# Attention projections of the second group and of the next layer spread over two PSUM banks, the widened q copied straight from PSUM, and the next layer's first tile formed in halves

## The chip, the cores and the metric

The kernel runs on all 8 cores of one Trainium2 chip, each with 16 of the 128 graphs of 64 nodes, worked on as 8 units of two graphs. The cores do not talk to each other. The metric is the device time in microseconds (us) of the slowest core. A profile is one execution of the program, recorded on every core; unless said otherwise a row is from core 7, the slowest.

## The reference

The input is `x` (128 graphs, 64 nodes, 128 features) and a weighted adjacency `adj`. Four layers follow each other, each as `x = layernorm(x + layer(x, adj))`. The change touches the second (attention) and third (an edge MLP with a norm inside):

```python
# second layer: attention over all pairs of nodes (i, j)
h_self = x @ W_self_w + W_self_b
h_nb   = x @ W_nb_w + W_nb_b
pre    = (h_self @ A1_i)[:, :, None, :] + (h_nb @ A1_j)[:, None, :, :] + A1_b
scores = relu(pre) @ A2_w + A2_b
attn   = softmax(where(adj == 0, -1e9, scores))
out    = relu(h_self + attn @ h_nb)

# third layer: an MLP on every pair, normalised, then summed with weights adj
hi, hj = x @ W1[:H], x @ W1[H:]
y      = layernorm(relu(hi[:, :, None] + hj[:, None] + b1) @ W2 + b2)
out    = sum_j adj[i, j] * y[i, j]
```

The first layer has the same form of pair MLP (two rounds of it), the fourth is a normalised graph convolution. All is in fp32.

## The kernel before

Every engine has a queue written out by hand, in `block.tensor` (PE), `block.vector` (DVE), `block.scalar` (ACT), `block.gpsimd` (POOL) and `block.sync` (SP, which only starts transfers). An instruction runs when those ahead of it on its engine have run and the semaphore counts that it waits for are reached; so a wait also holds whatever is queued behind it.

**Attention (`l1`).** The 8 units are handled as two groups, g = 0 and 1, of 4 units (512 columns). For each group five steps of projection run: step 0 transposes the normed nodes `xs1`, steps 1 to 4 multiply by a weight and give `hs`, `hn`, `p1` and `q1` (`l1_lin_pe` on PE, `l1_lin_act` copies each out on ACT). All five use one PSUM bank, `proj` (the first half of `side`), so each waits until ACT has emptied the bank. `l1_widen_q` then copies `q1` a second time, into half g of the PSUM tensor `q_wide` (the same memory as `wide[0]`), where DVE reads it.

The group's 64 x 64 pairs are 16 tiles of 2048 columns. A tile is formed by DVE (`l1_form`, 11 tiles of group 0 and 10 of group 1, as max(p, q)) or by POOL (`l1_pool_form`, 5 and 6 tiles, into one of two buffers `pool_tile`, with a relu by ACT, `l1_relu`, behind it). PE takes the tiles by position 0 to 15 and adds their scores up in a bank (`l1_score`); POOL's tiles are at positions 4, 6, 9, 12, 14 of group 0 and 1, 3, 6, 8, 11, 13 of group 1. POOL reuses a buffer once the tile before the last one has been scored. DVE's tiles go to four slots of `pairs`, in the order of `FORM_ORDER`, and a slot is free once the tile four places earlier has been used.

When the scores of a group are complete, DVE masks and shifts them (`l1_top`, `l1_cut`), ACT takes the exponential (`l1_exp`), DVE sums (`l1_total`), POOL divides (`l1_weigh`), PE transposes the weights (`turn_weights`, into the bank `misc`), ACT copies them (`copy_blocks`), PE multiplies (`l1_combine`), DVE adds and takes statistics (`l1_take`, `norm_var`), ACT takes the root (`norm_std`) and writes the normed nodes (`stage`). `l1_neighbours_pe` and `l1_neighbours_act` move `hn` into another layout through `wide[1]`. POOL prepares masks with two additions of 512 columns (`l1_mask`, L793 and L797) per group, in its queue behind that group's tiles.

**Third layer (`l2`).** Its projections have three steps per group (`l2_lin_pe`, `l2_lin_act`), again in `proj`: the transpose, `p2` and `q2` (they overwrite `p1` and `q1`). 32 tiles follow. DVE forms a tile (`l2_form`, L908) and ACT (`l2_relu`, L919) or, from tile 2 on for even tiles, DVE itself (`l2_clip_dve`, L913) applies the relu. PE multiplies a tile in two halves, h = 0 into `wide[0]` and h = 1 into `wide[1]` (`l2_product`, L934, four matmul instructions each). ACT squares each half into `pool_tile` (`l2_square`, L941), which frees the half of `wide`: product (tile, h) waits for the square before the last, `2 * tile + h - 1`. PE then adds up the squares (`l2_mean`, L953). In PE's queue a tile is: product h = 0, mean of the tile before, product h = 1.

The end of attention's group 1 is woven into these tiles. The positions 14 and 15 of its scores are left for tiles 0 and 1 (`LATE_POS`). ACT's queue inside the tile loop, which matters below, reads:

```python
l2_square(act, tile, 0)
...
if tile == 8:
    norm_std(act, 1, 1)
...
l2_square(act, tile, 1)
```

and DVE has `l1_take(v, 1, sums_b)` and `norm_var(v, 1, 1)` behind `l2_form` of tile 11. `norm_std` waits for `norm_var`, that for `l1_take`, and that for PE's `l1_combine(pe, 1, sums_b)`.

Of the kernel before, what the change touches and what calls it, by code (L numbers as in the profile page):

```python
# [29 lines left out]
NG = 2  # L30
GU = NU // NG
CH = 512
# [43 lines left out]
              + [("l2", 0), ("l1", 1, EARLY), ("l2", 1), ("l1", 1, EARLY + 1)]  # L76
              + [("l2", tile) for tile in range(2, NG * TILES)])
# [50 lines left out]
def program(nc, out, x_nodes, x_feats, adj_cross, adj_diag, adj_nodes_d, adj_rows_d,  # L128
# [12 lines left out]
    with ctx:  # L141
# [526 lines left out]
        def lin_mul(pe, s, mat, src, count):  # L668
            pe.wait_ge(s["lin_out"], count)
            nc.tensor.matmul(proj[:, :], w[:, mat, :], src, start=True, stop=True).then_inc(s["lin_filled"], 1)  # L670
# [12 lines left out]
        def l1_lin_act(act, g, j):  # L683
            act.wait_ge(l1["lin_filled"], 5 * g + j + 1)
            if j == 2:
                after(act, l1["n_filled"], g)
            if j == 0:
                m = nc.scalar.copy(flat_xt(xt1, g), proj[:, :])
            elif j == 4:
                m = nc.scalar.mul(q1[:, g, :], proj[:, :], -1.0)  # L690
            else:
                dst, bias = ((hs[:, g, :], C_BSELF), (hn[:, :], C_BNB), (p1[:, g, :], C_A1B))[j - 1]
                m = nc.scalar.activation(dst, proj[:, :], ACT.Identity, bias=cols[:, bias:bias + 1])
            m.then_inc(l1["lin_out"], 1)

        def l1_widen_q(act, g):

            act.wait_ge(l1["lin_out"], 5 * (g + 1))
            if g == 0:
                act.wait_ge(near["maxed"], 8 * NEAR_L0 - 1)  # L700
            nc.scalar.copy(q_wide[:, g * CH:(g + 1) * CH], q1[:, g, :]).then_inc(l1["q_out"], 1)  # L701
# [183 lines left out]
        def l2_lin_pe(pe, g, j):  # L885
            if j == 0:
                pe.wait_ge(l1["lin_out"], 5 * NG)
                lin_turn(pe, l2, xs2, g, 3 * g)
            else:
                lin_mul(pe, l2, (W1A, W1B)[j - 1], flat_xt(xt2, g), 3 * g + j)  # L890

        def l2_lin_act(act, g, j):
            act.wait_ge(l2["lin_filled"], 3 * g + j + 1)
            if j == 0:
                m = nc.scalar.copy(flat_xt(xt2, g), proj[:, :])
            elif j == 1:
                m = nc.scalar.activation(p2[:, g, :], proj[:, :], ACT.Identity, bias=cols[:, C_B1:C_B1 + 1])
            else:
                m = nc.scalar.copy(q2[:, g, :], proj[:, :])
            m.then_inc(l2["lin_out"], 1)  # L900

        def l2_form(v, g, t):
            tile = TILES * g + t
            if t == 0:
                v.wait_ge(l2["lin_out"], 3 * g + 3)
            form_slot_free(v, "l2", tile)
            a, c = tile_in(p2, q2, g, t)
            nc.vector.tensor_tensor(tile_out(forms[:, form_slot("l2", tile), :]), a, c, ALU.add).then_inc(l2["formed"], 1)  # L908

        def l2_clip_dve(v, tile):  # L910
            v.wait_ge(l2["formed"], tile + 1)
            slot = forms[:, form_slot("l2", tile), :]
            nc.vector.tensor_scalar(slot, slot, 0.0, None, ALU.max) \  # L913
                .then_inc(l2["clipped"], 1)

        def l2_relu(act, tile):
            act.wait_ge(l2["formed"], tile + 1)
            slot = forms[:, form_slot("l2", tile), :]
            nc.scalar.activation(slot, slot, ACT.Relu).then_inc(l2["relued"], 1)  # L919

        def l2_product(pe, tile, h):

            by_dve = sum(t <= tile for t in CLIPPED_BY_DVE)
            if h == 0 and tile in CLIPPED_BY_DVE:
                pe.wait_ge(l2["clipped"], by_dve)
            elif h == 0:
                pe.wait_ge(l2["relued"], tile + 1 - by_dve)
# [249 lines left out]
        def _(v):  # L1177
# [50 lines left out]
            for form in FORM_ORDER[DVE_TILES[0] + EARLY:]:  # L1228
# [60 lines left out]
        def _(act):  # L1289
# [36 lines left out]
            l1_widen_q(act, 0)  # L1326
# [36 lines left out]
            for tile in range(NG * TILES):  # L1363
# [4 lines left out]
                if tile == 2:  # L1368
                    l1_exp(act, 1)
                if tile == 5:  # L1370
# [61 lines left out]
        def _(pe):  # L1432
# [22 lines left out]
            lin_at = (7, 9, 10, 12, 14)  # L1455
            for pos in range(TILES):
# [8 lines left out]
                if pos in lin_at:  # L1465
                    l1_lin_pe(pe, 1, lin_at.index(pos))
                if pos == 5:
                    l1_neighbours_pe(pe, 0)
            pe.wait_ge(near["r_out"], NEAR_L0)
            pe.wait_ge(l1["c_out"], 1)  # L1470
            l1_score_c(pe, 1)
            for pos in range(LATE_POS[0]):
# [5 lines left out]
                if 8 <= pos < 11:  # L1478
                    l2_lin_pe(pe, 0, pos - 8)
# [115 lines left out]
```

## Time and profile before

| what | value |
|---|---|
| median of 3 runs | 508.04 us (507.26 to 508.74) |
| the profiled execution | 508.06 us |
| its span on core 7, first to last instruction | 506.3 us |
| spans of cores 0 to 7 | 503.7, 505.1, 503.6, 503.4, 502.9, 504.6, 500.9, 506.3 us |
| mean granted TensorE clock, cores 0 to 7 | 0.982, 0.979, 0.980, 0.981, 0.980, 0.975, 0.980, 0.981 |
| busy share of core 7's span | PE 92%, DVE 81%, ACT 45%, POOL 39% |

The time is that of the slowest core and some 1.8 us longer than its span. Attention's tiles run from about 182 to 243 us, those of the third layer from 243 to 409 us. In the profile a busy share is an average over stages that are bound by different engines, so the stage around the change has to be read by itself.

### The profile page before, as it was taken

To read this page: it belongs to the slowest core of one execution; us is meant where nothing else is said; L and a number is where in the kernel's file an instruction comes from. 1 tells how busy PE (TensorE), PEld (TensorE's weight loads), DVE (VectorE), ACT (ScalarE), POOL (GpSimd) and SP (SyncE) were. 2 spreads that over 40 slices of the span, in tenths; PEclk is the share of its full clock that TensorE was granted. 3 is DMA by queue.
4 is the path that set the end of the run, shared out by engine and by line. 5 is a ranking of instruction groups with operands and counts; after the bars stand their busy time and mean duration, and the time that the engine had idled before them with its cause. 6 is when DMAs were issued, how large, how long until landed. Compare 5 with 4: busy or idle time off the path is not lost.

```text
span 506.3 us, 7230 instructions; the slowest of 8 cores (500.9 to 506.3 us)
## 1 busy us (share of the span) xinstructions
PE 463.6 (92%) x2666; PEld 169.2 (33%) x2666; DVE 408.2 (81%) x414; ACT 227.5 (45%) x421; POOL 195.5 (39%) x301
## 2 busy tenths in 40 slices
PE   2898999999999989869899999999999998999983
PEld 1233333333333323222233433333433323333332
DVE  5699999999999899698979654778554369999986
ACT  2013322232223426667667486766766533222323
POOL 1344677444654269797102000001014015556441
PEclk9999999999999999989999999999999999999995
DMA  4720000000000000000000000000000000000001
GB/s 105 229 78 12 10 9 10 13 12 9 9 16 9 1 1 1 1 0 2 0 1 1 0 1 0 0 1 0 1 1 8 9 4 13 8 10 11 9 0 41
DMA packets 12490, 8.19 MB, mean 16 GB/s; under 512 B 10272, under 2 KB 11168, under 8 KB 12456
## 3 DMA queue, kind: packets, MB, share of 16 engines
q1 hardware_dynamic: 11672, 6.20, 4.4%
q0 software_dynamic: 352, 1.08, 0.7%
q10 hardware_dynamic: 432, 0.46, 0.4%
q8 instruction: 21, 0.34, 0.3%
q14 instruction: 13, 0.11, 0.1%
HBM read 4.85 MB, written 0.52 MB: 11 GB/s over the span
## 4 chain that ended last, share of the span: by engine, by line
PE 69%; DVE 15%; issue 7%; ACT 5%; POOL 2%; DMA 2%; ACTq 0%; POOLq 0%; DVEq 0%
PE wide L934 20%; PE wide L342 14%; PE sums_b L355 13%; DVE pairs L485 8%; PE side L953 3%; PE sums_b L953 3%; DVE pairs L731 3%; PE misc L280 2%; PE side L670 2%; PE side L759 2%; DMA rows<-in_row_pack 1%; POOL pool_tile L742 1%; PE misc L370 1%; ACT pool_tile L941 1%; ACT pairs L919 1%
## 5 line engine op out<-in xcount | busy, mean ns | idle before, releaser
L485 DVE TENSOR_TENSOR pairs<-wide,c_neg 128x1024 f32<-128x1024 f32 x186 | 219.4, 1218 | 21.7 <-PE wide L342 20.5
L342 PE MATMUL wide<-spread,sel 128*128 128x512 bf16 x372 | 114.0, 391 | 12.9 <-DVE pairs L485 7.9
L934 PE MATMUL wide<-pairs,w 128*128 128x512 f32 x256 | 121.4, 609 | 2.3 <-ACT pool_tile L941 1.9
L908 DVE TENSOR_TENSOR pairs<-p,q 128x2048 f32<-128x2048 f32 x32 | 73.2, 2291 | 40.1 <-PE wide L934 29.3
L355 PE MATMUL sums_b<-pairs,windows 128*32 128x512 f32 x768 | 102.9, 609 | 0.5 <-DVE pairs L485 0.3
L941 ACT ACTIVATE pool_tile<-wide,cols 128x1024 f32<-128x1024 f32 x64 | 71.0, 1115 | 46.1 <-PE wide L934 45.7
L934 PEld LDWEIGHTS wide<-pairs,w 128*128 128x128 f32 x256 | 45.7, 190 | 71.0 <-issue 65.7
L342 PEld LDWEIGHTS wide<-spread,sel 128*128 128x128 bf16 x372 | 25.2, 98 | 110.2 <-DVE pairs L485 77.1
L508 POOL TENSOR_TENSOR a_full<-a_sb,rows 128x128 f32<-128x128 f32 x23 | 14.4, 625 | 89.5 <-ACT a_sb L418 89.4
L731 DVE TENSOR_TENSOR pairs<-p,wide 128x2048 f32<-128x2048 f32 x19 | 42.3, 2276 | 4.1 <-ACT wide L701 4.1
L742 POOL TENSOR_TENSOR pool_tile<-p,q 128x2048 f32<-128x2048 f32 x11 | 39.6, 3621 | 7.5 <-PE sums_b L759 3.7
L443 ACT ACTIVATE r_sb<-sums_b,block_of 128x128 f32<-128x128 f32 x92 | 26.3, 369 | 32.2 <-PE sums_b L355 32.2
L418 ACT COPY a_sb<-misc 128x128 f32<-128x128 f32 x24 | 6.4, 265 | 66.6 <-PE misc L280 53.8
L976 POOL TENSOR_TENSOR weights<-inv_rows,adj_rows 128x512 f32<-128x512 f32 x2 | 2.6, 1292 | 86.1 <-DVE inv_rows L970 86.1
L919 ACT ACTIVATE pairs<-pairs 128x2048 f32<-128x2048 f32 x17 | 32.3, 1902 | 3.4 <-DVE pairs L908 3.4
L520 POOL TENSOR_TENSOR r_half<-r_sb 128x256 f32<-128x256 f32 x23 | 16.8, 732 | 37.1 <-ACT r_sb L443 37.1
L355 PEld LDWEIGHTS sums_b<-pairs,windows 128*32 128x32 f32 x768 | 15.6, 108 | 41.5 <-issue 30.9
L548 POOL TENSOR_TENSOR x<-f_sums,o_sb 128x128 f32<-128x128 f32 x22 | 10.1, 458 | 36.5 <-ACT o_sb L455 35.9
L455 ACT COPY o_sb<-misc 128x128 f32<-128x128 f32 x22 | 5.9, 266 | 38.8 <-PE misc L377 38.8
L450 ACT COPY rt_sb<-misc 128x128 f32<-128x128 f32 x24 | 6.4, 265 | 36.4 <-PE misc L372 36.3
L747 ACT ACTIVATE pool_tile<-pool_tile 128x2048 f32<-128x2048 f32 x11 | 21.0, 1908 | 3.7 <-POOL pool_tile L742 3.6
L913 DVE TENSOR_SCALAR pairs<-pairs 128x2048 f32<-128x2048 f32 x15 | 19.1, 1275 | 0.5
(188 smaller groups left out, 514.6 us busy)
## 6 DMA issues: line engine op xcount, KB each, us to landing
spread<-parts SPq DMA_DIRECT2D x142, 16.0 KB
w<-in_mats SPq DMA_DIRECT2D x1, 768.0 KB, 8.9
rows<-in_row_pack SPq DMA_DIRECT2D x1, 640.0 KB, 7.9
adj_rows<-in_adj_rows_d POOLq DMA_DIRECT2D x1, 512.0 KB, 5.9
adj_loops<-in_adj_diag POOLq DMA_DIRECT2D x1, 512.0 KB, 6.6
x<-in_x_nodes SPq DMA_DIRECT2D x1, 512.0 KB, 8.4
x_t<-in_x_feats SPq DMA_DIRECT2D x1, 384.0 KB, 8.1
adj_blocks<-in_adj_cross SPq DMA_DIRECT2D x1, 320.0 KB, 5.7
```

The costliest lines, as they stand in the source:

```text
L342: m = nc.tensor.matmul(near_bank(s, k, b)[:, h * CH:(h + 1) * CH], sel[:, 2 * b + h, :], spread[:, s % 2, k * CH:(k + 1) * CH], start=True ...
L355: m = nc.tensor.matmul(near_sums[32 * q:32 * q + 32, :], windows[:, s % 4, q, 32 * k:32 * k + 32], pairs[:, pairs_slot(s, k), q * CH:(q + ...
L443: m = nc.scalar.activation(r_sb[:, e, :], near_sums[:, e * D:(e + 1) * D], ACT.Copy, scale=block_of[:, e:e + 1])
L485: nc.vector.tensor_tensor(pairs[:, pairs_slot(s, k), b * 2 * CH:(b + 1) * 2 * CH].rearrange("p (i d) -> p i d", d=D), near_bank(s, k, b)[: ...
L731: nc.vector.tensor_tensor(tile_out(forms[:, form_slot("l1", g, n), :]), a, c, ALU.max).then_inc(l1["formed"], 1)
L742: nc.gpsimd.tensor_tensor(tile_out(pool_tile[:, m % 2, :]), a, c, ALU.subtract).then_inc(l1["pooled"], 1)
L747: nc.scalar.activation(pool_tile[:, m % 2, :], pool_tile[:, m % 2, :], ACT.Relu).then_inc(l1["relued"], 1)
L908: nc.vector.tensor_tensor(tile_out(forms[:, form_slot("l2", tile), :]), a, c, ALU.add).then_inc(l2["formed"], 1)
L919: nc.scalar.activation(slot, slot, ACT.Relu).then_inc(l2["relued"], 1)
L934: m = nc.tensor.matmul(wide[h][:, c * CH:(c + 1) * CH], w[:, W2C, :], forms[:, form_slot("l2", tile), (2 * h + c) * CH:(2 * h + c + 1) * C ...
L941: nc.scalar.activation(squares[:, tile % 2, h, :], wide[h][:, :], ACT.Square, bias=cols[:, C_B2C:C_B2C + 1]) \
L953: m = nc.tensor.matmul(scores[g][32 * q:32 * q + 32, :], window_mean[:, 31 - t:63 - t], squares[:, tile % 2, q // 2, (q % 2) * CH:(q % 2 + ...
```

## The change

It has five parts.

1. Group 1's projections in attention use two banks: steps 2 and 4 (`hn`, `q1`) go to `misc`, the others to `proj`. They stand at positions 7, 8, 8, 9, 9 in PE's queue instead of 7, 9, 10, 12, 14, and wait only for what they read and for their own bank. ACT does steps 2, 3 and 4 ahead of the relu of POOL's last tile.
2. For group 1 ACT writes `q_wide` directly from `misc`, ahead of `q1`; the separate copy is gone.
3. The third layer's `q2` goes through `misc`, so its matmul follows that of `p2` at once; for group 0 both stand at position 9 (they were at 9 and 10).
4. `FORM_ORDER` has the third layer's tile 1 ahead of the first late attention tile, and tile 2 ahead of the second; PE scores these late tiles behind tiles 1 and 2 instead of 0 and 1. What follows for group 1 is a tile later as well: top, cut and total, exponential, transpose, copy, and `l1_combine` (tile 8 instead of 7). `l1_take` and `norm_var` (tile 11 of DVE) and `norm_std` (tile 8 of ACT) stay.
5. The third layer's tile 0 is formed and relued in two halves of 1024 columns, and each product waits for its own half.

```diff
@@ FORM_ORDER
-              + [("l2", 0), ("l1", 1, EARLY), ("l2", 1), ("l1", 1, EARLY + 1)]
-              + [("l2", tile) for tile in range(2, NG * TILES)])
+              + [("l2", 0), ("l2", 1), ("l1", 1, EARLY), ("l2", 2), ("l1", 1, EARLY + 1)]
+              + [("l2", tile) for tile in range(3, NG * TILES)])
@@ projections
+        def l1_lin_bank(g, j):
+            return misc[:, :] if g == 1 and j in (2, 4) else proj
@@ l1_lin_pe
-                lin_mul(pe, l1, mat, src, 5 * g + j)
+                before = (j if g == 0 else (0, 1, 1, 2, 3)[j])
+                lin_mul(pe, l1, mat, src, 5 * g + before, l1_lin_bank(g, j))
@@ l1_lin_act
             elif j == 4:
-                m = nc.scalar.mul(q1[:, g, :], proj[:, :], -1.0)
+                if g == 1:
+                    nc.scalar.mul(q_wide[:, g * CH:(g + 1) * CH], bank, -1.0).then_inc(l1["q_out"], 1)
+                m = nc.scalar.mul(q1[:, g, :], bank, -1.0)
@@ l2_lin_pe
-                lin_mul(pe, l2, (W1A, W1B)[j - 1], flat_xt(xt2, g), 3 * g + j)
+                lin_mul(pe, l2, (W1A, W1B)[j - 1], flat_xt(xt2, g), 3 * g + 1, (proj, misc[:, :])[j - 1])
@@ l2_form
-            nc.vector.tensor_tensor(tile_out(forms[:, form_slot("l2", tile), :]), a, c, ALU.add).then_inc(l2["formed"], 1)
+            out_of = tile_out(forms[:, form_slot("l2", tile), :])
+            for rows_of in (slice(0, 16), slice(16, 32)) if tile == 0 else (slice(0, 32),):
+                nc.vector.tensor_tensor(out_of[:, rows_of], a[:, rows_of], c[:, rows_of], ALU.add) \
+                    .then_inc(l2["formed"], 1)
@@ l2_relu
+            if tile == 0:
+                act.wait_ge(l2["formed"], 1)
+                nc.scalar.activation(slot[:, 0:2 * CH], slot[:, 0:2 * CH], ACT.Relu).then_inc(l2["relued"], 1)
+                act.wait_ge(l2["formed"], 2)
+                nc.scalar.activation(slot[:, 2 * CH:4 * CH], slot[:, 2 * CH:4 * CH], ACT.Relu).then_inc(l2["relued"], 1)
@@ block.vector
-                if tile == 3:
+                if tile == 4:
                     l1_top(v, 1)
                     l1_cut(v, 1)
-                if tile == 5:
+                if tile == 6:
                     l1_total(v, 1)
                 if tile == 11:
                     l1_take(v, 1, sums_b)
@@ block.scalar
             l1_lin_act(act, 1, 1)
+            l1_lin_act(act, 1, 2)
             l1_relu(act, 0, 3)
-            l1_lin_act(act, 1, 2)
-            l1_relu(act, 0, 4)
             l1_lin_act(act, 1, 3)
             l1_lin_act(act, 1, 4)
-            l1_widen_q(act, 1)
+            l1_relu(act, 0, 4)
...
-                if tile == 2:
+                if tile == 3:
                     l1_exp(act, 1)
-                if tile == 5:
+                if tile == 6:
                     copy_blocks(act, l1, 1, misc)
                 if tile == 8:
                     norm_std(act, 1, 1)
@@ block.tensor
-            lin_at = (7, 9, 10, 12, 14)
+            lin_at = (7, 8, 8, 9, 9)
...
-            pe.wait_ge(l1["c_out"], 1)
+            pe.wait_ge(l1["q_out"], 2)
             l1_score_c(pe, 1)
...
-                if tile < len(LATE_POS):
-                    l1_score(pe, 1, LATE_POS[tile])
-                if tile == 5:
+                if 1 <= tile < 1 + len(LATE_POS):
+                    l1_score(pe, 1, LATE_POS[tile - 1])
+                if tile == 6:
                     turn_weights(pe, l1, 1, misc)
-                if tile == 7:
+                if tile == 8:
                     pe.wait_ge(l1["cut"], 2)
                     l1_combine(pe, 1, sums_b)
```

## Rows read from the trace of the kernel before

**Rows 1.** The page of the profile, its head.
```profile
span 506.3 us, 7230 instructions; the slowest of 8 cores (500.9 to 506.3 us)
```

**Rows 2.** Timeline of DVE (start us, us, instruction, idle before and its releaser).
```profile
194.69 13.26 DVE L731 TENSOR_TENSOR pairs<-p,wide 128x2048 f32<-128x2048 f32 x6
212.02 2.29 DVE L731 TENSOR_TENSOR pairs<-p,wide 128x2048 f32<-128x2048 f32 x1 [4.07 <-ACT wide L701]
...
238.68 2.48 DVE L908 TENSOR_TENSOR pairs<-p,q 128x2048 f32<-128x2048 f32 x1 [0.72 <-ACT q L899]
241.08 3.37 DVE L731 TENSOR_TENSOR pairs<-p,q 128x2048 f32<-128x2048 f32 x1
```

**Rows 3.** Timeline of POOL, 197 to 242 us.
```profile
198.62 7.20 POOL L742 TENSOR_TENSOR pool_tile<-p,q 128x2048 f32<-128x2048 f32 x2 [0.76 <-PE side L759]
205.78 1.29 POOL L793 TENSOR_TENSOR score_add<-mask,c_score 128x512 f32<-128x512 f32 x1
...
211.45 7.20 POOL L742 TENSOR_TENSOR pool_tile<-p,q 128x2048 f32<-128x2048 f32 x2 [3.02 <-ACT q L690]
...
237.73 1.28 POOL L793 TENSOR_TENSOR score_add<-mask,c_score 128x512 f32<-128x512 f32 x1
239.09 3.21 POOL L797 TENSOR_TENSOR score_add<-score_add,fill 128x512 f32<-128x512 f32 x1
```

**Rows 4.** Timeline of PE, from the third layer's first projection to its tile 2.
```profile
233.21 0.63 PE L665 MATMUL side<-ident,xs 128*128 128x128 f32 x4 [1.03 <-ACT xs L656]
...
243.16 3.70 PE L934 MATMUL wide<-pairs,w 128*128 128x512 f32 x8 [0.39 <-ACT pairs L919]
...
249.75 2.40 PE L934 MATMUL wide<-pairs,w 128*128 128x512 f32 x4 [1.89 <-ACT pool_tile L941]
...
257.13 1.98 PE L934 MATMUL wide<-pairs,w 128*128 128x512 f32 x4
```

**Rows 5.** Timeline of PE, transpose and positions 8 to 10.
```profile
199.30 0.66 PE L665 MATMUL side<-ident,xs 128*128 128x128 f32 x4
199.88 1.06 PE L759 MATMUL side<-pairs,window_a 128*32 128x512 f32 x8
200.76 1.04 PE L759 MATMUL side<-pool_tile,window_a 128*32 128x512 f32 x8
201.74 1.12 PE L670 MATMUL side<-xt,w 128*128 128x512 f32 x2
202.79 1.07 PE L759 MATMUL side<-pairs,window_a 128*32 128x512 f32 x8
```

**Rows 6.** Timeline of ACT, the first copy of group 1's projections.
```profile
199.99 0.59 ACT L688 COPY xt<-side 128x512 f32<-128x512 f32 x1
```

**Rows 7.** Timeline of ACT, relu of tile 1 and the squares of tile 0.
```profile
246.69 1.91 ACT L919 ACTIVATE pairs<-pairs 128x2048 f32<-128x2048 f32 x1 [2.68 <-DVE pairs L908]
248.50 2.10 ACT L941 ACTIVATE pool_tile<-wide,cols 128x1024 f32<-128x1024 f32 x2
```

**Rows 8.** Timeline of PE on core 0, tile 1, whose clock stayed.
```profile
248.82 1.96 PE L934 MATMUL wide<-pairs,w 128*128 128x512 f32 x4 [1.89 <-ACT pool_tile L941]
```

**Rows 9.** Busy time and granted clock (fourth number) of PE, core 7.
```profile
249.70:256.00 6.30, 6.25 (x16) 0.73 0.00 0
```

**Rows 10.** Timeline of PE, the longest wait in the last stage's tiles.
```profile
419.93 0.60 PE L342 MATMUL wide<-spread,sel 128*128 128x512 bf16 x2 [1.29 <-DVE pairs L485]
```

**Rows 11.** Timeline of PE: start of the combine, then tile 8's first product.
```profile
285.91 0.44 PE L868 MATMUL sums_b<-n_full,w_blocks 128*64 128x128 f32 x4
...
288.97 1.88 PE L934 MATMUL wide<-pairs,w 128*128 128x512 f32 x4
```

**Rows 12.** Timeline of DVE: group 1's norm statistics.
```profile
290.80 0.38 DVE L630 BATCH_NORM_AGGREGATE mean_var<-halves 128x2 f32<-128x6 f32 x4
```

**Rows 13.** Timeline of ACT, the root of those statistics, its table load ahead.
```profile
292.02 1.28 ACT L635 ACT_TABLE_LOAD   x1
293.31 0.30 ACT L635 ACTIVATE std<-mean_var,cols 128x4 f32<-128x4 f32 x1
```

More of the change, by code:

```diff
@@ L686, in l1_lin_act, with l1_widen_q @@
                 after(act, l1["n_filled"], g)
+            bank = l1_lin_bank(g, j)
             if j == 0:
-                m = nc.scalar.copy(flat_xt(xt1, g), proj[:, :])
+                m = nc.scalar.copy(flat_xt(xt1, g), bank)
             elif j == 4:
-                m = nc.scalar.mul(q1[:, g, :], proj[:, :], -1.0)
+                if g == 1:
+                    nc.scalar.mul(q_wide[:, g * CH:(g + 1) * CH], bank, -1.0).then_inc(l1["q_out"], 1)
+                m = nc.scalar.mul(q1[:, g, :], bank, -1.0)
             else:
                 dst, bias = ((hs[:, g, :], C_BSELF), (hn[:, :], C_BNB), (p1[:, g, :], C_A1B))[j - 1]
-                m = nc.scalar.activation(dst, proj[:, :], ACT.Identity, bias=cols[:, bias:bias + 1])
+                m = nc.scalar.activation(dst, bank, ACT.Identity, bias=cols[:, bias:bias + 1])
             m.then_inc(l1["lin_out"], 1)
[L696 to L701, printed above, removed]
+        def l1_widen_q(act):
+            act.wait_ge(l1["lin_out"], 5)
+            act.wait_ge(near["maxed"], 8 * NEAR_L0 - 1)
+            nc.scalar.copy(q_wide[:, 0:CH], q1[:, 0, :]).then_inc(l1["q_out"], 1)
         def tile_in(p, q, g, t):
@@ L898, in l2_lin_act @@
             else:
-                m = nc.scalar.copy(q2[:, g, :], proj[:, :])
+                m = nc.scalar.copy(q2[:, g, :], misc[:, :])
             m.then_inc(l2["lin_out"], 1)
@@ L916, in l2_relu @@
         def l2_relu(act, tile):
-            act.wait_ge(l2["formed"], tile + 1)
             slot = forms[:, form_slot("l2", tile), :]
-            nc.scalar.activation(slot, slot, ACT.Relu).then_inc(l2["relued"], 1)
+            if tile == 0:
[3 more added lines that the diff above has]
+                nc.scalar.activation(slot[:, 2 * CH:4 * CH], slot[:, 2 * CH:4 * CH], ACT.Relu).then_inc(l2["relued"], 1)
+            else:
+                act.wait_ge(l2["formed"], tile + 2)
+                nc.scalar.activation(slot, slot, ACT.Relu).then_inc(l2["relued"], 1)
         def l2_product(pe, tile, h):
@@ L925, in l2_product @@
                 pe.wait_ge(l2["clipped"], by_dve)
+            elif tile == 0:
+                pe.wait_ge(l2["relued"], h + 1)
             elif h == 0:
-                pe.wait_ge(l2["relued"], tile + 1 - by_dve)
+                pe.wait_ge(l2["relued"], tile + 2 - by_dve)
             if tile == 0 and h == 0:
@@ L1464, in _ @@
                     l1_score_c(pe, 0)
-                if pos in lin_at:
-                    l1_lin_pe(pe, 1, lin_at.index(pos))
+                for j in range(5):
+                    if pos == lin_at[j]:
+                        l1_lin_pe(pe, 1, j)
                 if pos == 5:
+                    pe.wait_ge(l1["c_out"], 1)
                     l1_neighbours_pe(pe, 0)
             pe.wait_ge(near["r_out"], NEAR_L0)
-            pe.wait_ge(l1["c_out"], 1)
+            pe.wait_ge(l1["q_out"], 2)
             l1_score_c(pe, 1)
@@ L1477, in _ @@
                     l1_combine(pe, 0, wide[0][:, 0:CH])
-                if 8 <= pos < 11:
-                    l2_lin_pe(pe, 0, pos - 8)
+                if pos == 8:
+                    l2_lin_pe(pe, 0, 0)
+                if pos == 9:
+                    l2_lin_pe(pe, 0, 1)
+                    l2_lin_pe(pe, 0, 2)
                 if pos == 12:
```

8 lines of the change are left out of this document (4 added, 4 removed).

## The prediction

> **What bounds the kernel now.** The time is that of the slowest core; the profiled execution took 508.06 us with a span of 506.3 us on core 7 [rows 1], and the median of the runs is 508.04, so what I add to or take from this span I add to the median too. I read first the cores' spans and clocks, then the timeline of each engine over 195 to 330 us, then the waits. The busy shares mislead here. From 243 us on, PE runs the third layer's tiles nearly without a gap, so any time by which its tile 2 starts earlier stays until the end, unless PE is made to wait later. Before 243 us nothing is bound by one engine: DVE waits 4.07 us for the widened q [rows 2], POOL waits 3.02 us for `q1` [rows 3], PE waits for both. The question is which of these chains reaches the first product at 243.16 [rows 4].
>
> **Part 1 and 2, the projections.** The order up to position 8 is unchanged: transpose at 199.30, position 8 at 199.88. A score takes 0.88 us in the queue, 0.98 ahead of a projection, a projection 1.05 [rows 5]. Projection 1 can start at 199.88 + 0.98 = 200.86; what it reads is copied by 199.99 + 0.59 = 200.58 [rows 6], no wait. Projection 2 follows in its own bank at 201.91, position 9 at 202.96 (before 200.76), projections 3 and 4 at 203.94 and 204.99. ACT empties each bank in the meantime, in copies of 0.6 to 0.7 us, with one relu (1.9) between. Step 4 leaves PE at 206.05 and `q_wide` is written by 206.8, `q1` by 207.4 (before 211.4). DVE's six forms end at 194.69 + 13.26 = 207.95 [rows 2], so its 4.07 us of idling go.
>
> They do not carry through. PE's sum of work is the same, so position 15 still ends near 211.6, and `l1_top` of group 0, DVE's next but one, waits for it. More important is POOL. It reuses a buffer only when position 9 has been scored, which now ends at 204.0 + 0.1 for the signal. Its fifth tile of group 0 runs 204.1 to 207.7 (before 202.2 to 205.8), the two additions of the mask take 2 x 1.3, and group 1's first POOL tile starts at 207.7 + 2.6 = 210.35 instead of 211.45 [rows 3]. The relu of that fifth tile ends at 207.7 + 1.9 = 209.6, just when PE comes to position 14. From the first POOL tile the chain is POOL, relu, score of position 1, next POOL tile, weights, transpose, blocks, combine, take, norm, `stage`, and no piece of it changes. **Gain here: 211.45 - 210.35 = 1.1 us.** Bounds: nothing if the additions or position 14 slip by as much, 4.07 if I have misjudged POOL's place.
>
> **Part 3.** The transpose of the third layer starts 1.1 earlier, 232.1 instead of 233.21 [rows 4]. PE's work from there to the first product is the same 9.95 us less 0.39 of waiting for the relu of tile 0, and small changes of order give 0.25 more: 243.16 becomes 241.4. `q2` is ready at 236.4, when DVE still has its last form until 236.9, so DVE's 0.72 of waiting goes [rows 2]. **Another 0.65 us**, 1.75 in sum.
>
> **Part 5, the halves.** ACT stands ahead of tile 0 with the relu of POOL's last tile, until 238.6. Whether the first half or the whole tile is relued next, PE comes to product 0 at 241.4. The halves are worth nothing unless tile 0 is late; then up to 1.0, half a relu.
>
> **Part 4, tiles 0 to 2.** Before, PE does tile 0, the late score, then waits 1.89 us for ACT (relu of tile 1, then square 0) and starts tile 1 at 249.75 [rows 4, 7]. Now tile 1 is formed right behind tile 0. But POOL's second pair of mask additions falls just there. In the rows the first addition is under way at 238.68 and the form takes 2.48 instead of 2.28; the second addition is to start at 239.09, lasts 3.21 instead of 1.28, and the form that begins at 241.08 takes 3.37 [rows 2, 3]. I read this as turns: 241.08 less 239.09 is what the addition waits for the form, and the 1.1 us that it then runs is what the next form loses. After the change the first addition starts at 236.6, ahead of the form (236.9), and holds it until 237.9; half A runs to 239.05, the second addition to 240.25, half B to 241.35, tile 1 to 243.55. With the excess of the rows alone (0.2 + 1.1) it would be 242.8, without collision 241.5. ACT then needs relu 1.9 and square 1.0, and 0.15 passes until PE moves (248.50 + 1.1 to 249.75) [rows 4, 7]: product (1, 0) starts at 246.65. PE is ready at 245.2: a wait of 1.45 (bounds 0 and 1.9). That is 3.1 earlier than 249.75, but the late score which filled the time before is still to be done, 1.0: 2.1 net.
>
> The Trainium skill, in "SBUF — State Buffer", section "SBUF: two separate sides", has the port pair of VectorE and GpSimd as an exclusive lock for a whole instruction when a VectorE operation has two SBUF inputs. The stretched rows agree (3.21 against 1.28), and by it the wait at tile 1 is the 1.45, by the mere excess of the rows it would be 0.7.
>
> **The clock.** Core 7 runs tile 1 slowly: 2.40 us for the product at 249.75 where core 0 takes 1.96 for the same one [rows 4, 8], at a mean granted clock of 0.73, a mixture of 1.2 and 2.4 GHz [rows 9]. From 249.75 to 257.13 are 7.4 us against 5.8 at 2.4 GHz: 1.6 us lost. Five of the eight cores show this behind the same 1.89 us wait, three don't. Nowhere do 1.29 us of waiting bring it [rows 10], so I take 1.45 as too short for it. With this 1.6, core 7 is 3.7 us earlier at tile 2 like for like; core 0, 2.1.
>
> **What is made late.** `l1_combine` moves behind tile 8, but ACT still has `norm_std` between the squares (8, 0) and (8, 1). Let T be the end of PE's product (8, 1). The combine starts at T; the statistics are complete 290.80 + 0.38 - 285.91 = 5.27 us later [rows 11, 12]. ACT waits for them, takes the root (0.3), then square (8, 1) (1.1): T + 6.7. The table load ahead of the root (1.28) needs no statistics and lies in the wait [rows 13]; if it came behind, 1.3 more. PE meanwhile does the combine (288.97 - 285.91 = 3.06) and product (9, 0) (1.8), then needs square (8, 1) for its mean at T + 4.9. **It waits 1.85 us.** Before, the combine was a tile (4.6 us) earlier and the root was ready when ACT came to it. Behind the wait stand the mean, all later products, and with them the rest of the program. DVE's form of tile 12 is late too, with some 8 us to spare. ACT's other late pieces (exponential, copy of blocks) moved by the same one tile as what they wait for, and cost what they did.
>
> **Sum.** A core with no clock loss in either kernel: -1.75 + 1.45 + 0.1 (second half of tile 0) - 1.9 (the old wait) gives -2.1, and +1.85 gives -0.25. The clock: a wait of 1.85 at tile 8 should bring the loss of 1.6 about as often as 1.89 did at tile 1, so it drops out over the cores. 508.04 - 0.25 = **507.8 us**.
>
> **Rivals.**
> *No change within what can be told* (my forecast, -0.25, from 506.9 to 509.0 by the small terms): 0.52. 0.3%, or 1.5 us, is about what a measurement of this kernel can tell from none.
> *The collision costs less.* If the additions slip past the forms, the 1.45 go and 508.04 - 1.7 = 506.3 results; if also core 7 keeps its clock at both waits, 504.7. For it: `q2` might come early enough to let DVE go first. Against: the addition would then lie in half A or tile 1. It counts as faster: 0.16.
> *The wait at tile 8 is hidden.* If ACT did not hold square (8, 1), 508.04 - 2.1 = 505.9, and without the lost clock 504.3. Against it stands ACT's order. 0.10.
> *The 4.07 us of DVE arrive whole.* 508.04 - 4.07 + 1.85 = 505.8. Against it: POOL's 1.1. 0.07.
> *Slower: the clock is lost twice.* If the wait at tile 1 is 1.9 and not 1.45, it behaves as 1.89 did, beside the one at tile 8. 507.8 + 0.45 + 1.6 = 509.9. It decides from a wait between 1.29 (never) and 1.89 (five of eight). 0.15.
>
> Faster by over 0.3% 0.33, within 0.3% 0.52, slower 0.15. The range is from the wait hidden with some of the clock kept, 505.0, to the clock lost at both, 509.8.
>
> **What would show it.** DVE's idle ahead of group 1's first form gone, and a new one ahead of `l1_top`; POOL's L742 behind the mask 1.1 us earlier; product 0 about 241.4; a wait of PE at tile 1 of 1 to 2 us on ACT, with POOL's L797 stretched in it; and a new wait of PE's L953 of some 1.85 us on ACT two products behind the combine. If that one is missing or the first product is earlier than 240, the prediction is wrong on the fast side; if the granted clock falls behind both waits, on the slow side.

## The result and the profile after

The changed kernel takes 506.61 us (median of 20 runs) beside 507.87 us for the kernel before on the same chips: a ratio of 0.9977, 95% interval 0.9966 to 0.9988. That is 1.2 us, under the 0.3% that I had called no change, but the interval leaves out 1: a small gain and not none. The forecast was 507.8 us and no change, range 505.0 to 509.8. On another chip the ratio came out as 0.9978 (0.9964 to 0.9992). One of the 20 runs of either kernel took over 550 us, in a slow state that comes with any kernel, and the ratios leave such runs out.

The profiled execution of the changed kernel took 505.47 us, its slowest core (1) a span of 503.7 us; it is one of the kernel's five fastest. The cores start their tiles up to 4 us apart, so I compare stretches of one core, measured from an event on PE: from the transpose of group 1's nodes (L665 behind position 7, 199.30 in [rows 5]) to product (0, 0), which I call stretch A, and from there to the last product of the third layer, stretch B. All line numbers from about 690 on are higher after the change (L759 is L766, L934 is L952, L953 is L971, L742 is L749, L908 is L917, L941 is L959). The runs below have numbers of their own: in e3 and e7 the products are L944, the squares L951, the relus L929; in e6 each is one higher than after the change; e10 and e11 have those of before.

The timeline of PE on core 1, which answers to [rows 5] and [rows 4] (start us, us, instruction, idle before and its releaser):

```profile
197.80 0.66 PE L665 MATMUL side<-ident,xs 128*128 128x128 f32 x4
198.38 1.07 PE L766 MATMUL side<-pairs,window_a 128*32 128x512 f32 x8
199.38 1.13 PE L670 MATMUL side<-xt,w 128*128 128x512 f32 x2
200.34 1.02 PE L670 MATMUL misc<-xt,w 128*128 128x512 f32 x2
201.29 1.07 PE L766 MATMUL side<-pool_tile,window_a 128*32 128x512 f32 x8
...
214.26 1.07 PE L766 MATMUL sums_b<-pool_tile,window_a 128*32 128x512 f32 x8 [2.83 <-ACT pool_tile L754]
...
218.00 1.94 PE L766 MATMUL sums_b<-pool_tile,window_a 128*32 128x512 f32 x8 [1.08 <-ACT pool_tile L754]
...
221.58 1.06 PE L843 MATMUL misc<-ident,weights 128*128 128x128 f32 x4
...
231.33 0.63 PE L665 MATMUL side<-ident,xs 128*128 128x128 f32 x4 [1.02 <-ACT xs L656]
...
240.41 1.98 PE L952 MATMUL wide<-pairs,w 128*128 128x512 f32 x4
242.59 1.96 PE L952 MATMUL wide<-pairs,w 128*128 128x512 f32 x4 [0.20 <-ACT n_full L866]
245.75 1.95 PE L952 MATMUL wide<-pairs,w 128*128 128x512 f32 x4 [1.21 <-ACT pool_tile L959]
...
286.15 0.44 PE L875 MATMUL sums_b<-n_full,w_blocks 128*64 128x128 f32 x4
...
289.21 1.88 PE L952 MATMUL wide<-pairs,w 128*128 128x512 f32 x4
292.81 1.06 PE L971 MATMUL side<-pool_tile,window_mean 128*32 128x512 f32 x8 [1.72 <-ACT pool_tile L959]
```

The two projections stand together, the second into `misc`. Product (0, 0) comes 42.6 us behind the transpose (41.2 to 42.6 on the eight cores) against 43.9 before. Then PE waits 0.20 us and, ahead of tile 1, 1.21 us; and at 292.81 there is the new wait, 1.72 us ahead of tile 8's mean. ACT's timeline shows who holds it:

```profile
283.35 1.12 ACT L959 ACTIVATE pool_tile<-wide,cols 128x1024 f32<-128x1024 f32 x1 [0.60 <-PE wide L952]
284.48 1.28 ACT L635 ACT_TABLE_LOAD   x1
291.46 0.30 ACT L635 ACTIVATE std<-mean_var,cols 128x4 f32<-128x4 f32 x1 [5.69 <-DVE mean_var L630]
291.66 2.10 ACT L959 ACTIVATE pool_tile<-wide,cols 128x1024 f32<-128x1024 f32 x2
```

The row at 283.35 is square (8, 0); then comes the root's table load. The root itself stands waiting for its statistics for 5.69 us, and the squares (8, 1) and (9, 0), the last row, run only behind it; PE's mean of tile 8 needs (8, 1). The table load lies inside the wait, as forecast.

DVE's timeline answers to [rows 2], POOL's to [rows 3]:

```profile
193.19 15.46 DVE L738 TENSOR_TENSOR pairs<-p,wide 128x2048 f32<-128x2048 f32 x7
210.15 0.70 DVE L810 TENSOR_TENSOR side<-side,mask 128x512 f32<-128x512 f32 x1 [1.49 <-PE side L766]
...
236.01 6.65 DVE L917 TENSOR_TENSOR pairs<-p,q 128x1024 f32<-128x1024 f32 x3
```

```profile
202.47 3.62 POOL L749 TENSOR_TENSOR pool_tile<-p,q 128x2048 f32<-128x2048 f32 x1 [1.73 <-PE side L766]
206.05 1.28 POOL L800 TENSOR_TENSOR score_add<-mask,c_score 128x512 f32<-128x512 f32 x1
...
208.65 10.77 POOL L749 TENSOR_TENSOR pool_tile<-p,q 128x2048 f32<-128x2048 f32 x3
...
235.87 1.29 POOL L800 TENSOR_TENSOR score_add<-mask,c_score 128x512 f32<-128x512 f32 x1
237.23 2.14 POOL L804 TENSOR_TENSOR score_add<-score_add,fill 128x512 f32<-128x512 f32 x1
```

Six forms have become seven in a row: group 1's first form follows without the 4.07 us of idling, and DVE idles 1.49 us ahead of `l1_top` instead. POOL's fifth tile waits 1.73 us for position 9. The two halves and tile 1 together take 6.65 us where 4.55 is free of collisions (below), and the second addition 2.14 instead of 1.28.

### The profile page after: what moved, and what is told of

Its sections match the earlier page's. It is cut to its first block, busy times and chain, and to the rows that moved or that the text cites. A ratio compares the mean times of both kernels' runs of the same rounds, so it can differ in the third digit from the quotient of the medians.

```text
span 503.7 us, 7233 instructions; the slowest of 8 cores (501.3 to 503.7 us)
## 1 busy us (share of the span) xinstructions
PE 462.1 (92%) x2666; PEld 169.3 (34%) x2666; DVE 409.3 (81%) x415; ACT 227.3 (45%) x422; POOL 194.4 (39%) x301
## 4 chain that ended last, share of the span: by engine, by line
PE 67%; DVE 16%; issue 7%; ACT 5%; POOL 3%; DMA 2%; ACTq 0%; POOLq 0%; DVEq 0%
PE wide L952 20%; PE wide L342 14%; PE sums_b L355 13%; DVE pairs L485 8%; PE side L971 3%; PE sums_b L971 3%; DVE pairs L738 3%; PE misc L280 2%; ACT pool_tile L959 1%; POOL pool_tile L749 1%; PE misc L370 1%; DVE pairs L917 1%; ACT pairs L935 1%; DMA rows<-in_row_pack 1%; PE sums_b L766 1%
## 5 line engine op out<-in xcount | busy, mean ns | idle before, releaser
L952 PE MATMUL wide<-pairs,w 128*128 128x512 f32 x256 | 121.2, 607 | 1.4 <-ACT pool_tile L959 1.2
L917 DVE TENSOR_TENSOR pairs<-p,q 128x2048 f32<-128x2048 f32 (+1 forms) x33 | 75.7, 2309 | 35.4 <-PE wide L952 25.3
L959 ACT ACTIVATE pool_tile<-wide,cols 128x1024 f32<-128x1024 f32 x64 | 70.9, 1114 | 39.1 <-PE wide L952 38.6
L952 PEld LDWEIGHTS wide<-pairs,w 128*128 128x128 f32 x256 | 45.4, 189 | 69.8 <-issue 66.5
L749 POOL TENSOR_TENSOR pool_tile<-p,q 128x2048 f32<-128x2048 f32 x11 | 39.6, 3620 | 7.2 <-PE sums_b L766 4.7
L738 DVE TENSOR_TENSOR pairs<-p,wide 128x2048 f32<-128x2048 f32 x19 | 42.3, 2277 | 0.0
L935 ACT ACTIVATE pairs<-pairs 128x2048 f32<-128x2048 f32 x16 | 30.4, 1903 | 1.5 <-DVE pairs L917 1.5
L355 PEld LDWEIGHTS sums_b<-pairs,windows 128*32 128x32 f32 x768 | 15.6, 108 | 41.6 <-issue 30.9
L563 POOL TENSOR_SCALAR f_sums<-rows,node 128x128 f32<-128x128 f32 x32 | 19.1, 603 | 0.3
```

The lines of the kernel that those rows point to most:

```text
L355: m = nc.tensor.matmul(near_sums[32 * q:32 * q + 32, :], windows[:, s % 4, q, 32 * k:32 * k + 32], pairs[:, pairs_slot(s, k), q * CH:(q + ...
L738: nc.vector.tensor_tensor(tile_out(forms[:, form_slot("l1", g, n), :]), a, c, ALU.max).then_inc(l1["formed"], 1)
L749: nc.gpsimd.tensor_tensor(tile_out(pool_tile[:, m % 2, :]), a, c, ALU.subtract).then_inc(l1["pooled"], 1)
L917: nc.vector.tensor_tensor(out_of[:, rows_of], a[:, rows_of], c[:, rows_of], ALU.add) \
L952: m = nc.tensor.matmul(wide[h][:, c * CH:(c + 1) * CH], w[:, W2C, :], forms[:, form_slot("l2", tile), (2 * h + c) * CH:(2 * h + c + 1) * C ...
L959: nc.scalar.activation(squares[:, tile % 2, h, :], wide[h][:, :], ACT.Square, bias=cols[:, C_B2C:C_B2C + 1]) \
```

## The clock

Busy time and granted clock (fourth number: 1 is 2.4 GHz, 0.5 is 1.2 GHz) of PE around attention's tiles and the tiles 0 to 2, on core 5 of the kernel before and core 1 of the changed one:

```profile
240.00:262.00 22.00, 19.73 (x72) 0.92 0.00 1
```

```profile
210.00:230.00 20.00, 15.21 (x142) 0.83 0.00 1
240.00:262.00 22.00, 20.59 (x80) 1.00 0.00 1
288.00:300.00 12.00, 10.28 (x44) 1.00 0.00 1
```

Both kernels lose clock at 210 to 230 us. In the profiles, behind the wait at tile 1 five of eight cores of the kernel before lose it again; of the changed kernel no core loses it, neither there nor at tile 8. Stretch B is 163.64 us on each of its eight cores, against 161.9 on the three and 163.5 on the five cores before. So a core that kept its clock before is 1.75 us slower in B, and one that lost it is as fast as it was. The mean over the cores:

| | stretch A | stretch B | sum |
|---|---|---|---|
| before | 43.90 | 162.93 | 206.83 |
| after | 41.88 | 163.64 | 205.53 |
| difference | -2.0 | +0.7 | -1.3 |

1.3 us are 0.26% of the time; the runs gave 0.23%.

The other executions have no profile, but the span and mean clock of each core are on record. They show that the profile flatters the changed kernel a little: the mean span over all cores is 502.5 us in it and 502.9 over the 19 executions that count, against 503.8 and 503.9 before, and the mean clock 0.984 and 0.983, against 0.980 in both. In 6 of the 30 executions of the changed kernel (19 here, 11 of a0 below) the slowest core has a clock of 0.973, which no core of its two profiles has (0.981 at least). So some cores of the changed kernel do lose more clock; where, these numbers do not show (but see e6).

## The experiments

Each of the twelve was timed against the kernel before on the same chip. Stretches are means over the eight cores of its profile; their sum less 206.83, over 508, plus 1, is what the two stretches alone would make of the ratio. The intervals reach 0.0009 to 0.0017 to either side, and the chips differ between some rows, so rows that lie closer than that are not told apart by their ratios.

| run | A | B | from the stretches | ratio (95%) |
|---|---|---|---|---|
| a0_changed | 41.9 | 163.6 | 0.9975 | 0.9978 (0.9964, 0.9992) |
| e3_whole_tile0 | 42.8 | 162.7 | 0.9974 | 0.9985 (0.9973, 0.9997) |
| e7_projections_only | 43.3 | 162.0 | 0.9971 | 0.9963 (0.9952, 0.9975) |
| e10_late_tiles_order_only | 44.0 | 162.7 | 0.9996 | 0.9987 (0.9978, 0.9996) |
| e1_root_a_tile_later | 42.1 | 162.9 | 0.9964 | 0.9964 (0.9949, 0.9978) |
| e2_combine_at_7 | 41.6 | 161.8 | 0.9933 | 0.9956 (0.9942, 0.9970) |
| e4_mask_between_pool_tiles | 41.9 | 161.8 | 0.9938 | 0.9944 (0.9927, 0.9961) |
| e5_both | 41.7 | 161.0 | 0.9919 | 0.9904 (0.9887, 0.9920) |
| e8_mask_and_combine_at_7 | 41.9 | 160.0 | 0.9902 | 0.9894 (0.9878, 0.9910) |
| e9_weights_before_third_pool_tile | 43.1 | 160.0 | 0.9925 | 0.9914 (0.9900, 0.9927) |
| e11_mask_only | 43.7 | 160.8 | 0.9954 | 0.9943 (0.9930, 0.9955) |
| e6_longer_wait | 42.3 | 166.0 | 1.0029 | 1.0027 (1.0017, 1.0038) |

**a0_changed.** No edit.

> The changed kernel again, as the reference for the runs beside it. Theory A (the ledger and the clock): product (0, 0) 1.25 us earlier, a wait of 1.2 us at tile 1 and of 1.72 us at tile 8, neither followed by a lower clock, where the kernel before loses 1.6 us behind its 1.89 us wait on five cores of eight: the span of a core from product (0, 0) to the last product is 163.65 us on every core, against 161.9 or 163.5 before. Ratio to the kernel before 0.9977. Theory B (the clock plays no part, the difference came from elsewhere): the ratio repeats, but cores of the kernel before that lose the clock are not the ones that set its time.

Stretch B came out as 163.6 us on all cores, the waits as 1.2 and 1.72 us, no lower clock behind them: 0.9978. In the kernel before, the three slowest cores of the profile (7, 1 and 5) are among the five that lost it, as theory A wants.

**e7_projections_only and e10_late_tiles_order_only.** The change cut in two. e7 is the changed kernel with parts 4 and 5 taken back: the order below, the work of group 1 at its old tiles, tile 0 whole.

```diff
-              + [("l2", 0), ("l2", 1), ("l1", 1, EARLY), ("l2", 2), ("l1", 1, EARLY + 1)]
+              + [("l2", 0), ("l1", 1, EARLY), ("l2", 1), ("l1", 1, EARLY + 1)]
...
-                if 1 <= tile < 1 + len(LATE_POS):
-                    l1_score(pe, 1, LATE_POS[tile - 1])
+                if tile < len(LATE_POS):
+                    l1_score(pe, 1, LATE_POS[tile])
```

e10 is the kernel before with the opposite lines alone: the order of the late tiles and group 1 a tile later.

> The kernel before with the parts on the projections alone (two banks, q_wide at once, both third-layer projections at position 9); the order of the late tiles, the later group 1 and the halves are taken back. Theory A: product (0, 0) comes some 0.5 to 1.2 us earlier than before, the wait of about 1.9 us ahead of product (1, 0) stays (with the collision perhaps 2.5) and so does the clock loss on most cores, no wait at tile 8; the time is 0 to 1.2 us under the kernel before. Rival: the projections carry all of the gain, ratio 0.9977 or lower.

> The kernel before with part 4 alone: the order of the late attention tiles and group 1 a tile later, projections and tile 0 as before. If the ledger holds: nothing changes up to product (0, 0); the wait ahead of tile 1 shrinks from 1.9 to some 0.8 us without a lower clock, the wait of 1.7 us at tile 8 comes, and product (0, 0) to the last product takes 162.7 us, against 161.9 or (with the clock lost) 163.5 before; the time is within 0.15% of the kernel before. Rival: part 4 carries the gain of the change, ratio 0.998 or lower.

e7's PE on core 1:

```profile
242.32 3.70 PE L944 MATMUL wide<-pairs,w 128*128 128x512 f32 x8 [0.83 <-ACT pairs L929]
...
248.91 1.96 PE L944 MATMUL wide<-pairs,w 128*128 128x512 f32 x4 [1.89 <-ACT pool_tile L951]
```

e7 got 0.9963, the rival's side: the projections alone gain at least what the whole change does. The old wait of 1.89 us is there, but seven cores kept their clock behind it, which I had not expected. On the eighth (core 7) the clock had been low at 223 to 230 us, well before product (0, 0); its wait became 2.96 us, and it kept its clock behind that too. e10 came out as forecast: A unchanged, a wait of 0.7 us at tile 1, the wait of 1.72 us at tile 8, B 162.7 us on every core. Its PE on core 0:

```profile
246.50 1.95 PE L934 MATMUL wide<-pairs,w 128*128 128x512 f32 x4 [0.68 <-ACT pool_tile L941]
...
293.55 1.06 PE L953 MATMUL side<-pool_tile,window_mean 128*32 128x512 f32 x8 [1.72 <-ACT pool_tile L941]
```

The order of the late tiles thus saves about 1 us at tile 1 and costs 1.7 at tile 8; what it gives is only that the clock loss of five cores does not occur. Since the projections alone (e7) do without that loss too, parts 4 and 5 together add nothing to them that these runs can tell.

**e1_root_a_tile_later and e2_combine_at_7.** Two ways to take the new wait away.

```diff
 e1
-                if tile == 8:
+                if tile == 9:
                     norm_std(act, 1, 1)
 e2
-                if tile == 8:
+                if tile == 7:
                     pe.wait_ge(l1["cut"], 2)
                     l1_combine(pe, 1, sums_b)
```

> The changed kernel with group 1's norm_std at ACT's tile 9 instead of tile 8, nothing else. If ACT's order is the cause of the new wait, as predicted: the 1.72 us wait ahead of the mean of tile 8 is gone, product (0, 0) to the last product takes 161.9 us, and the median falls by 1.7 us against the changed kernel, some 504.9. Rival: PE only meets the same lateness elsewhere (stage and projections of group 1 come late, product (16, 0) waits), and the time stays at 506.6.

> The changed kernel with l1_combine of group 1 back behind tile 7 instead of 8, nothing else: the other way to take the new wait away. The statistics are then ready a tile earlier, ACT finds them when it comes to norm_std, the 1.72 us wait is gone and the median is 1.7 us under the changed kernel. Rival: the combine at 7 now waits for copy_blocks, which moved to tile 6, and gives back over 0.5 us.

e2 did what was expected in the stretch: the wait is gone, B is 161.84 us, 1.8 us less, though the ratio moved by only 0.0022, 1.1 us. Part of this is the profile: it is the fastest of e2's twelve executions (503.75 us, median 504.89), and none of its cores has the longer A of about 42.5 us that three cores of the changed kernel's profile have. e1 was a half miss: B fell by 0.75 us only where 1.7 was expected. ACT and PE of e1, core 3:

```profile
292.26 1.90 ACT L935 ACTIVATE pairs<-pairs 128x2048 f32<-128x2048 f32 x1
294.18 1.28 ACT L635 ACT_TABLE_LOAD   x1
295.48 0.30 ACT L635 ACTIVATE std<-mean_var,cols 128x4 f32<-128x4 f32 x1
```

```profile
296.82 1.06 PE L971 MATMUL side<-pool_tile,window_mean 128*32 128x512 f32 x8 [0.99 <-ACT pool_tile L959]
```

At tile 9 a relu of 1.9 us stands ahead of the root, and now nobody waits for the statistics, so the table load (1.28) runs in time that ACT needs: relu, load and root delay square (9, 1), and PE waits 0.99 us for it. In the changed kernel the load had cost nothing because it lay in a wait. Tile 8, where ACT has no relu to do, is the right place once the statistics are early enough.

**e4_mask_between_pool_tiles and e11_mask_only.** The same edit on the changed kernel and on the kernel before.

```diff
             for n in range(3, POOL_TILES[1]):
                 l1_pool_form(g_eng, 1, n)
-            l1_mask(g_eng, 1)
+                if n == 3:
+                    l1_mask(g_eng, 1)
```

> The changed kernel with POOL's mask additions of group 1 moved ahead, behind its fourth tile of that group, where POOL idles 4.7 us. If the collision of these additions with DVE's forms makes the wait at tile 1: both forms of tiles 0 and 1 take their 2.3 us again, tile 1 is ready about 2 us earlier, the waits of 0.2 and 1.2 us at products (0, 1) and (1, 0) go, and the median falls by 1.4 us. Rival: the wait at tile 1 is ACT's own queue (relu, neighbours, relu, square), then it stays over 0.8 us and the time falls by less than 0.4.

> The kernel before, unchanged but for POOL's mask additions of group 1 behind its fourth tile. If their collision with DVE's forms is what makes tile 1 late there too: the forms take 2.3 us again, the wait of 1.9 us shrinks to about 0.6 us, no core loses the clock behind it, product (0, 0) to the last product takes 160.6 us, and the time is 0.995 of the kernel before. Rival: ACT's own queue sets the wait, then it stays over 1.3 us.

POOL and DVE of e4, core 5:

```profile
225.61 1.27 POOL L800 TENSOR_TENSOR score_add<-mask,c_score 128x512 f32<-128x512 f32 x1
226.96 1.27 POOL L804 TENSOR_TENSOR score_add<-score_add,fill 128x512 f32<-128x512 f32 x1
```

```profile
237.58 4.55 DVE L917 TENSOR_TENSOR pairs<-p,q 128x1024 f32<-128x1024 f32 x3
```

The additions take 1.27 each where POOL had idled, and the three forms 4.55 us instead of 6.65: the collision had cost DVE 2.1 us, as taking turns had given and not the 1.3 of the rows' excess. The Trainium skill ("SBUF — State Buffer", section "SBUF: two separate sides") calls the port pair that VectorE and GpSimd share an exclusive lock, held by the first comer for its whole instruction. The trace agrees within 0.3 us: by strict turns the forms would take 4.55, the 1.15 that is left of the first addition when they start, and 1.27 for the second, 6.97 in sum, against 6.65.

The waits of 0.20 and 1.21 us are gone and B is 161.75, 1.9 us less where 1.4 was expected. PE's rows on core 0 have the other 0.5: three products in one stream take 5.42 us, while in the changed kernel they are rows of 1.98, 1.96 and 1.95 us with waits between them, 5.89 in sum.

```profile
238.13 5.42 PE L952 MATMUL wide<-pairs,w 128*128 128x512 f32 x12
```

In the kernel before, the same edit leaves a wait of 0.80 us of the 1.89 (0.6 expected) on all eight cores, no core loses its clock there, B is 160.8 and the ratio 0.9943: this one edit gives more than the whole change.

**e3_whole_tile0.** `l2_relu`, `l2_product` and `l2_form` treat tile 0 like the others; the core of it:

```diff
-            for rows_of in (slice(0, 16), slice(16, 32)) if tile == 0 else (slice(0, 32),):
+            for rows_of in (slice(0, 32),):
```

> The changed kernel with the third layer's tile 0 formed and relued whole. Theory (halves hidden): without halves the relu of tile 0 ends about 1 us later and product (0, 0) starts 0.8 to 0.9 us later, but tile 1 is ready at the same moment, so the wait ahead of product (1, 0) shrinks from 1.2 to about 0.3 us and the time is unchanged within 0.3 us. Rival: the halves carry through, the time rises by 0.9 us.

A is 0.9 us longer, B 1.0 us shorter, and the wait of PE at tile 1 shrinks from 1.2 to 0.69 us (core 0; 0.3 expected): the time is unchanged within what can be told (0.9985, interval overlapping 0.9978).

```profile
242.25 3.70 PE L944 MATMUL wide<-pairs,w 128*128 128x512 f32 x8 [0.82 <-ACT pairs L929]
246.64 1.96 PE L944 MATMUL wide<-pairs,w 128*128 128x512 f32 x4 [0.69 <-ACT pool_tile L951]
```

**e6_longer_wait.** One copy more on ACT, behind the root at tile 8.

```diff
                 if tile == 8:
                     norm_std(act, 1, 1)
+                    nc.scalar.copy(filler[:, :], mask[:, 0, :])
```

> The changed kernel with one more copy of 128 x 512 on ACT (into a buffer that nobody reads) between norm_std and square (8, 1). The wait of PE at tile 8 grows by 0.5 us, from 1.72 to 2.2 us. Theory A (a wait of this length brings the lower clock, as the 1.89 us wait of the kernel before did on five of eight cores): at least five of eight cores show a granted clock under 1 behind it and lose 1.6 us more, the median rises by 0.5 + 1.6. Theory B (the clock loss at tile 1 of the kernel before depended on something else): the clock stays and the median rises by 0.5.

Core 0 of e6, timeline and granted clock:

```profile
294.12 1.48 PE L972 MATMUL side<-pool_tile,window_mean 128*32 128x512 f32 x8 [2.23 <-ACT pool_tile L960]
295.53 4.93 PE L953 MATMUL wide<-pairs,w 128*128 128x512 f32 x8
```

```profile
294.00:297.00 3.00, 2.88 (x10) 0.61 0.00 0
297.00:300.00 3.00, 3.00 (x7) 0.83 0.00 0
```

The wait is 2.23 us, and six of eight cores lose the clock behind it: B is 165.8 us there, 0.5 for the wait and 1.6 for the clock. The other two (1 and 5) had entered tile 1 differently and kept their clock at tile 8, behind the same 2.23 us:

```profile
245.66 3.27 PE L953 MATMUL wide<-pairs,w 128*128 128x512 f32 x4 [2.27 <-ACT pool_tile L960]
...
294.87 1.07 PE L972 MATMUL side<-pool_tile,window_mean 128*32 128x512 f32 x8 [2.23 <-ACT pool_tile L960]
```

Up to tile 8 e6 runs the work of the changed kernel, so what these two cores show can happen in it too: the clock is low at 223 to 229 us, A is 43.7 us, the wait at tile 1 grows to 2.3 us, and the clock is lost behind it. That is half of the rival "the clock is lost twice". It may be what the six cores at 0.973 did, but this is not shown, as no profile of the changed kernel caught one.

The ratio is 0.0050 above the changed kernel's 0.9977, 2.5 us, where theory A said 2.1; the two odd cores are part of the rest. A copy of 0.5 us on an engine that is busy 45% of the time thus costs 2.1 us on six of eight cores, four times its length.

**e5_both, e8_mask_and_combine_at_7, e9_weights_before_third_pool_tile.** Combinations: e5 is e1 + e4, e8 is e2 + e4, and e9 is e8 with

```diff
-            for n in range(3):
+            for n in range(2):
                 l1_pool_form(g_eng, 1, n)
             l1_weigh(g_eng, 0)
-            for n in range(3, POOL_TILES[1]):
+            for n in range(2, POOL_TILES[1]):
```

> Both edits together. If the two waits are independent: 3.1 us under the changed kernel, 503.5 us, with PE busy from product (0, 0) on and 160.5 us from there to the last product. Rival: with the first wait gone DVE or ACT is late at tiles 3 to 5 instead and the sum is under 2.3 us.

> The changed kernel with both causes of waiting taken away in the better of the tried ways: POOL's mask additions of group 1 behind its fourth tile, and l1_combine behind tile 7 (the table load of the root then stays off the path, which it did not where norm_std was moved). If the two add up: product (0, 0) to the last product takes 163.65 - 1.9 - 1.8 = 159.95 us, and the time is 0.988 of the kernel before. Rival: one hides the other, then over 161 us for that stretch.

> The kernel of the run beside it, with POOL's l1_weigh of group 0 ahead of its third tile of group 1 instead of behind it. If POOL's queue is what the transpose of the weights waits for: the chain from the transpose of group 1's nodes to product (0, 0) gets 1 to 1.5 us shorter (41.7 becomes 40.4), bounded by PE's own scores up to position 4, and the ratio falls by 0.002 to 0.003. Rival: the third tile's score at position 6 is then late by as much and nothing is gained.

In stretch B e5 and e8 add up from their parts: e5's is 161.03 us, 163.64 less 1.9 (e4) and 0.75 (e1), and above the 160.5 expected only because e1 gave less. In the ratio e5 gained more than its parts (0.0074 against 0.0014 + 0.0034); the slowest core of its executions stands only 0.8 us above the mean of the eight, against 1.9 in the changed kernel. e8's stretch B is 159.97 us (159.95 expected), PE has no wait over 0.8 us in it, and the kernel takes 502.14 us, 0.9894 of the kernel before. It is the fastest of all and beats the changed kernel by 0.8%. e9 missed: its A is 1.2 us longer, not shorter. On five cores (A 42.4 to 42.6 us) the transpose of the weights still stands behind PE's own scores at the lower clock. On the other three (1, 2 and 4, A 44.0 us) it does come early, but two things behind it come late, here on core 1:

```profile
219.95 0.66 PE L843 MATMUL misc<-ident,weights 128*128 128x128 f32 x4
...
230.80 0.77 PE L665 MATMUL side<-ident,xs 128*128 128x128 f32 x4 [2.52 <-ACT xs L656]
231.50 1.94 PE L766 MATMUL sums_b<-pairs,window_a 128*32 128x512 f32 x8
```

```profile
225.06 1.92 ACT L754 ACTIVATE pool_tile<-pool_tile 128x2048 f32<-128x2048 f32 x1 [1.66 <-POOL pool_tile L749]
226.99 1.28 ACT L635 ACT_TABLE_LOAD   x1
228.28 0.27 ACT L635 ACTIVATE std<-wide,cols 128x4 f32<-128x4 f32 x1
```

ACT must do the relu of POOL's later tile and then load its table before the root that the next layer needs; PE waits 2.52 us, and the score behind it takes 1.94 us in place of 1.06, at the lower clock.

## Why the prediction was right, and where it was not

**Order of the projections.** Right. DVE's 4.07 us went and did not carry through; 1.49 us of them came back ahead of `l1_top`. POOL's fifth tile is held by position 9 as worked out (4.67 us behind the transpose's start, 4.8 forecast), and its first tile of group 1 follows 10.85 us behind the transpose, 11.05 forecast.

**Product (0, 0).** Forecast 241.4 - 199.3 = 42.1 us behind the transpose, measured 41.9 in the mean. But the chain was not purely POOL's. On five cores PE waits for POOL's weights as forecast (0.2 to 0.7 us; A 41.2 to 41.7), on three (1, 5 and 7; A 42.5 to 42.6) it does not. On core 1 the weights are divided at 220.4 and the transpose starts at 221.58, behind PE's own scores at the lower clock (1.94 us each in place of 1.06). The spread of A goes with how long this lower clock lasts, and it differs between executions of one program: core 6 has 41.2 us here and 42.4 in a0.

**The halves.** The step that they are "worth nothing unless tile 0 is late" has the right result, but tile 0 was late: e3 shows product (0, 0) 0.9 us later without halves. There POOL's first addition had begun 0.14 us ahead of the form (core 0), and the two whole forms take 6.59 us instead of 4.55. I had worked the collision out for the halves and not for the whole tile. The wait at tile 1 swallows the difference.

**Tile 1.** 1.45 us forecast, 1.21 measured, 0.1 at the second half forecast, 0.20 measured; cause shown by e4, which moves nothing but the additions.

**Tile 8.** 1.85 forecast, 1.72 measured; cause shown by e2 and e10. A core that lost no clock in tiles 0 and 1 in either kernel comes out at (41.88 + 163.64) - (43.9 + 161.9) = -0.3 us, forecast -0.25. That this fits so well is partly luck: A came out 0.25 us better than forecast (-2.0 against -1.75), and B 0.25 worse (+1.75 against +1.5) although its waits were shorter, for the sum has no term for what an interrupted stream of products costs beside the wait (0.5 us for two interruptions in e4).

**The clock, the step that failed.** I had written that a wait of 1.85 us at tile 8 "should bring the loss of 1.6 about as often as 1.89 did at tile 1, so it drops out over the cores". In the profiles it does not: in the two of the changed kernel none of sixteen cores lost the clock behind the 1.72 us, nor did any of the 24 cores of e3, e4 and e10, which have the same wait, while five of eight had behind 1.89. The mean loss of 1.0 us per core, absent from the changed kernel's profiles, is most of their 1.3 us; as some unprofiled executions lost more clock, it is somewhat less than that over all runs. Either half of the change goes without the loss at tile 1 in its profile, the projections (e7) and the order (e10). e6 shows that half a microsecond more at tile 8 would have brought it on six cores of eight. Yet length alone does not decide: seven cores of e7 kept the clock behind 1.89 us and the eighth behind 2.96, and two of e6 behind 2.23. What else does stays open. So the forecast of no change beyond 0.3% held although this step was wrong: the clock was worth 0.2%, less than the margin.

## What to carry to other kernels

When a dependent chain is moved back by a step in one queue, move its waiting ends in every other queue too, or the first engine that still asks at the old place stops for all; and before moving an ACT root or exponential, see whether its table load was hidden in a wait that the move takes away. Put small POOL operations where POOL idles and DVE reads PSUM; beside a DVE operation with two SBUF inputs they made each engine wait for the other. (Group 0's two additions, at 206.05 and 207.41 on core 1 of the changed kernel, run beside DVE's forms from the PSUM tensor `wide` and take 1.28 us each, while the seven forms take 2.21 each.) Waits of PE near 2 us have two prices, with and without the clock behind them, so compare cores that kept it with cores that kept it.

## What the runs showed of the hardware

A wait of 1.72 us on PE cost the clock on none of forty cores (five profiles), 1.89 us on five of eight in one kernel and none of seven in another, 2.23 us on six of eight, 2.3 us on two of two, and 2.96 us not on the one core that had it. A loss cost 1.6 us over the next two tiles (161.9 against 163.5 us in stretch B of the kernel before). An ACT table load is issued ahead of the wait of the root that needs it: with the statistics late it ran at 284.48 and the root at 291.46 (changed kernel, core 1), and cost nothing; with them ready (e1) it stood in ACT's way for 1.28 us. And DVE's three forms (two of 1024 columns, one of 2048) take 4.55 us alone and 6.65 us with two POOL additions of 1.27 us each among them: the sum of the two engines' work, less 0.4.
